# A two-layer recurrent and expert kernel: layer 0's experts in two groups, one matmul per spread, scans in place

## The chip, the cores and the metric

The kernel runs on one core of a Trainium2 chip. The metric is the device time of one execution, in microseconds (us), as the median of several runs. Engines are called PE (matrix multiply), PEld (its weight loads), DVE (vector), ACT (scalar), POOL (GpSimd) and SP (the queue that issues most DMAs).

## The reference

The input x is 8 sequences of 512 tokens of 128 numbers, all in float32. Each layer does `x = x + s * silu(ffn(norm(x)))`, where s is a recurrent branch.

- Layer 0: s is a decayed running sum over the tokens, mixed with the input, followed by projections with a sigmoid gate. The ffn is a shared expert plus 8 routed experts (128 to 512 to 128, ReLU), two per token.
- Layer 1: s is a state space model with 16 states for each of 128 channels (16 heads of 8 channels). The ffn is again 8 experts (exact GELU), two per token, followed by a layer norm.

```python
def step(h, inp):                      # layer 1, per token
    dt_t, B_t, C_t, x_t = inp
    A_bar = jnp.exp(dt_t[..., None] * A[None, :, None, :])
    h = A_bar * h + (dt_t * x_t)[..., None] * B_t[:, :, None, :]
    y_t = jnp.einsum('bhdn,bhn->bhd', h, C_t)
    return (h, y_t)
```

B and C are linear in the head's own 8 inputs, so all channels of a head share them.

## The kernel before

**Order.** `plan()` (L48) writes one list of stages by hand. Each engine walks that list and issues its own part of each stage, so every queue keeps the list's order, SP's, ACT's and POOL's DMAs included. Semaphores say when a part may run.

**Units.** The experts' work is cut into units (`units()`, L19): 16 "shared" units (the shared expert on 256 tokens) and "blocks" (up to 256 rows that go to one expert). A unit is two halves: `up` (L586, eight matmul records into PH) and, for the unit before it, `down` (L604, sixteen records into PY). `halves(n)` issues n halves. ACT evicts `up` (L783), DVE adds the bias in `take` (L1221), and ACT's queue stores a block's rows (`keep`, L733). For a block, SP fetches rows and weights (`fetch`, L457) into 3 and 4 buffers; PE turns the rows (`turn`, L539).

**Groups.** Sequences go in pairs. A pair is routed (`logits`, `route`, `rank`, `place`), and POOL writes its rows into DRAM by expert with 16 indirect DMAs (`scatter`, L981). `PAIRS` says which pairs make a group. When a group's pairs are scattered, `open` (L1155 on DVE, L449 on SP) makes its table and pads. Before, layer 0 is one group of four pairs (39 blocks) and layer 1 two groups of two pairs (23 blocks each): 85 blocks, 101 units. A sequence's results come back by 8 gathers on POOL (`gather`, L995), which wait for all blocks of the group.

**Stages of time.** In the head, eight shared units run while the four pairs are routed and scattered. Then come the 39 blocks. In the gap that follows the first sequences are gathered, finished (`weigh_a` to `x1`), normalised, transposed (`x1T`), and their step sizes and first sets made (`dt`, `soft`, `dtu`, `set`, `lo`). Six shared units run in the gap and two after it.

**The state loop.** 128 steps t (8 sequences b by 16 states n). `set` (L628) multiplies x1T with weights on PE, so that GM has eight states of B (s = 0, 1) or C (s = 2, 3) in the eight rows of each head; ACT writes its rounded high part `bch` (L853) and DVE the rest `bcl` (L1271). `spread` (L632) copies one state's row to all rows of its head with a 0/1 matrix, one matmul for the high and one for the low part: into one of two banks PB for B and into the one bank PC for C. DVE does three operations a step: `bx` multiplies u with PB in place (L1277), `scan` runs the recurrence from `abar` and PB into `hb` (L1284), `m` multiplies `hb` with PC (L1294). POOL adds that to y (`sum_state`, L1017). The order of one step is: scan t, m and sum of t - 1, some halves of units by `PACE[t]`, spread_c t, spread_b t + 2, bx t + 1, and then the other stages that `put` assigned to t: the other sequences' layer 0 ends, the routing of layer 1, gathers, and the ends of layer 1 (`chain2`). 48 units run in the loop. Spread_b waits for the scan that frees its bank (L641), spread_c for the m that frees PC (L649).

Of the kernel before, what the change touches and what calls it, by code (L numbers as in the profile page):

```python
# [3 lines left out]
PAIRS = [[0, 1, 2, 3], [], [0, 1], [2, 3]]  # L4
# [10 lines left out]
NS, HALF = 16, 8  # L15
# [3 lines left out]
def units():  # L19

    out = []
    for o in range(4):
        if o < 2:
            out += [("shared", *divmod(i, 2)) for i in (range(LEAD) if o == 0 else range(LEAD, 2 * B))]
        out += [("block", o, k) for k in range(BLOCKS[o])]
    return out
# [3 lines left out]
    "gather0": [22, 28, 34, 40],  # L30
    "chain": [2, 5, 28, 34, 40, 46],
# [4 lines left out]
    "single": 4,  # L36
}
PACE = "1" * 8 + "0" * 14 + "1" * 48 + "1211" * 9 + "1" * 40
# [6 lines left out]
ENDS = [LEAD + BLOCKS[0], 16 + sum(BLOCKS[0:2]), 16 + sum(BLOCKS[0:3]), 16 + sum(BLOCKS)]  # L45


def plan():  # L48
# [62 lines left out]
    def mix(b):  # L111
# [5 lines left out]
    go(("rank", 0, 0), ("place", 0, 0), *scatters(0, 0)[0:3], ("logits", 1), ("xT", 0), ("stats", 2), ("power", 2),  # L117
       *scatters(0, 0)[3:], ("xT", 1), ("route", 1), ("rank", 0, 1), ("place", 0, 1), ("norm", 1), ("load", 3))
    halves(1)
    for stages in (  # L120
            [*mix(0), *scatters(0, 1)[0:3]], [("r_in", 0), ("stats", 3), ("power", 3)], [("v_in", 0), *scatters(0, 1)[3:]],
            [*mix(1)], [("xT", 2), ("rows", 2), ("nT", 4)], [("nT", 5), ("r_in", 1)], [("logits", 2)], [("route", 2), ("v_in", 1)],
            [("rank", 0, 2), ("place", 0, 2), *scatters(0, 2), ("xT", 3)], [("norm", 2), *mix(2)], [("r_in", 2)],
            [("v_in", 2), ("rows", 3), ("nT", 6)], [("nT", 7), *mix(3)], [("logits", 3), ("route", 3)]):
# [56 lines left out]
    def step_sizes(b):  # L181
        put(max(AT["dt"][b - 1], turned[b]),
            [[("dt", b)], [("soft", b), ("set", b, 0)], [("lo", b, 0)], [("set", b, 2), ("dtu", b)], [("lo", b, 2)]])

    for b in range(B):
        put(b * NS, [[("set", b, 1)], [("lo", b, 1), ("set", b, 3)], [("lo", b, 3)]])
    put(0, chain(1)[2:])
    turned, stored = {0: 0, 1: 6}, {0: 0, 1: 5}
    for b in range(1, B):
        if b >= 2:  # L190
            t = AT["chain"][b - 2]
            if b >= 4:
                put(AT["gather0"][b - 4], [gathers(0, b)[0:2], gathers(0, b)[2:4]])
            put(max(t - 2, stored[b - 2]), [[("x_load", b)]])
            turned[b] = put(t, chain(b))
            stored[b] = turned[b] - 1
        if b >= 2:
            step_sizes(b - 1)
    step_sizes(B - 1)
    t = 0  # L200
    for p in range(NP):
        t = put(max(AT["route1"][p], turned[2 * p + 1], t - 3), [[("logits1", p)], [("route1", p)], [("gate", p)]])
        t = put(t, [[("weight1", p), ("rank", 1, p)], [("place", 1, p)]])
        t = put(t, [scatters(1, p)[2 * i:2 * i + 2] for i in range(4)])
# [63 lines left out]
def run(nc, ctx, dram):  # L268
# [36 lines left out]
    mask_h, wset, wt = sb("mask_h", [P, P]), sb("wset", [P, 4, P]), sb("wt", [P, P])  # L305
    pick = sb("pick", [P, HALF, P], F32R)
# [25 lines left out]
    key, prob = sb("key", [P, JJ, E]), sb("prob", [P, JJ, E])  # L332
# [7 lines left out]
    rank, sl = sb("rank", [P, JJ, E]), sb("sl", [P, LP * JJ * K, E])  # L340
    slotf = [sb(f"slotf{i}", [P, NP, JJ * K]) for i in range(2)]
# [6 lines left out]
    le, lenb, ek, sub = sb("le", [1, NB, E]), sb("lenb", [1, NB, E]), sb("ek", [1, NB]), sb("sub", [1, NB])  # L348
# [13 lines left out]
    bch, bcl = sb("bch", [P, 4, S], F32R), sb("bcl", [P, 4, S], F32R)  # L362
# [5 lines left out]
    picks = abar[:, 2:4, :].rearrange("p k (m n) -> p (k m) n", n=P)  # L368
# [29 lines left out]
    set_hi = sem("set_hi")  # L398
# [45 lines left out]
    def _(sp):  # L444
# [12 lines left out]
        def fetch(m):  # L457
            _, o, k = UNITS[m]
            q = ORD[m]
            if k == 0:  # L460
                sp.wait_ge(spare_out, 16 * len(OPENED))
                sp.wait_ge(pad_out, 16 * E * (NTH[o] + 1))
                for i in range(2):
                    sp.wait_ge(scattered[i], 16 * JJ * K * ((o // 2 * NP + PAIRS[o][-1] + 2 - i) // 2))
# [9 lines left out]
            sp.dma_start(wst[q % WST][:, :], dram["ew1" if layer0(m) else "ew2"][ew]).then_inc(w_in[q % WST], 16)  # L474

# [18 lines left out]
        sp.dma_start(mask_h[:, :], dram["ws"][0]).then_inc(cst1_in, 16)  # L494
        sp.dma_start(wset[:, :, :], dram["ws"][1:5].rearrange("k p n -> p k n")).then_inc(cst1_in, 16)
# [17 lines left out]
    def _(pe):  # L513
# [118 lines left out]
        def spread(n, s, bank, done):  # L632
            pe.matmul(bank[:, :], pick[:, n % HALF, :], bch[:, s, :], start=True, stop=False)  # L633
            pe.matmul(bank[:, :], pick[:, n % HALF, :], bcl[:, s, :], start=False, stop=True).then_inc(done, 1)  # L634

        def spread_b(t):
            b, n = divmod(t, NS)
            if n % HALF == 0:
                pe.wait_ge(gm_taken, GM_USE["set", b, n // HALF] + 1)
            if t >= 2:  # L640
                pe.wait_ge(scan_made, t - 1)  # L641
            spread(n, n // HALF, PB[t % 2], b_done)

# [66 lines left out]
    def _(act):  # L710
# [336 lines left out]
    def _(dve):  # L1047
# [107 lines left out]
        def table(layer, g):  # L1155
# [9 lines left out]
            step(dve.tensor_tensor(lenb[:, :, :], le[:, :, :], nb[0:1, None, :].to_broadcast([1, NB, E]), ALU.mult))  # L1165
            step(dve.tensor_reduce(sub[:, :], lenb[:, :, :], AX.X, ALU.add))
# [102 lines left out]
        def set_low(b, s):  # L1269
            dve.wait_ge(set_hi, GM_SETS[b, s] + 1)  # L1270
            dve.tensor_tensor(bcl[:, s, :], GM[:, :], bch[:, s, :].bitcast(F32), ALU.subtract).then_inc(gm_taken, 1)  # L1271

        def state_in(t):
# [51 lines left out]
        for stage, *a in PLAN:  # L1325
# [29 lines left out]
            elif stage == "take":  # L1355
                if a == [LEAD]:
# [3 lines left out]
                    dve.tensor_tensor(wt[:, :], PB[0][:, 0:P], mask_h[:, :], ALU.mult)  # L1360
                    dve.tensor_tensor(wset[:, :, :], wset[:, :, :], mask_h[:, None, :].to_broadcast([P, 4, P]),
# [30 lines left out]
def lay_out(i):  # L1392
# [16 lines left out]
    def experts(*names):  # L1409
# [63 lines left out]
```

## Time and profile before

| what | us |
|---|---|
| median of 3 runs (989.15 to 995.64) | 989.76 |
| the profiled execution | 990.79 |
| its span, first to last instruction | 988.7 |

The profile is one execution. An engine's busy time leaves out register, semaphore and DMA-issuing instructions. Matmuls are pipelined: the length of one record holds latency, so the pitch from start to start tells what one costs. "PEclk" is the clock that TensorE was granted, as a share of full speed.

### The profile page before, as it was taken

Reading aid. Unit: us, or ns where it says so; the run is one execution under the profiler, and the core shown is the slowest. Engines: PE = TensorE matmul, PEld = TensorE weight load, DVE = VectorE, ACT = ScalarE, POOL = GpSimd, SP = SyncE. Lnnn points to the kernel's source line nnn. Section 1 sums busy time; section 2 is a strip of 40 time slices with the busy share of each in tenths; the row PEclk is TensorE's granted clock in tenths of the full one; section 3 lists DMA queues with packets and bytes.
Section 4 is the critical chain, followed back from the end, with each engine's and each line's share of the span. In section 5 each row is a group of like instructions: output and inputs, shape, how many; then the busy total and the mean of one; then the engine's idle time right before and its main releaser. Section 6 shows DMA issues by size and latency. Waiting matters only on the chain.

```text
span 988.7 us, 13309 instructions
## 1 busy us (share of the span) xinstructions
PE 720.1 (73%) x3772; PEld 591.9 (60%) x3772; DVE 616.5 (62%) x1383; ACT 460.3 (47%) x957; POOL 437.3 (44%) x405
## 2 busy tenths in 40 slices
PE   3877639999996666584359688986999879886321
PEld 3766528999995444353147577765777657763210
DVE  5645424411111499867657689686786997987884
ACT  1424115555553661512426573572585684773112
POOL 2566630000005643645755532655546645335772
PEclk9789559999998796665679868898999998999555
DMA  5201243777752110101144333333545454421112
GB/s 149 70 38 43 82 138 115 239 234 223 236 179 70 51 36 21 41 14 56 62 144 141 100 109 99 111 112 107 163 142 167 133 153 131 155 73 32 28 45 66
DMA packets 73694, 106.51 MB, mean 108 GB/s; under 512 B 9875, under 2 KB 58517, under 8 KB 73622
## 3 DMA queue, kind: packets, MB, share of 16 engines
q1 hardware_dynamic: 41618, 72.20, 24.0%
q0 software_dynamic: 8192, 16.79, 5.4%
q10 hardware_dynamic: 23812, 16.68, 5.2%
q8 instruction: 31, 0.51, 0.2%
q14 instruction: 41, 0.34, 0.1%
HBM read 78.37 MB, written 27.26 MB: 107 GB/s over the span
## 4 chain that ended last, share of the span: by engine, by line
PE 34%; POOL 21%; issue 19%; DVE 15%; ACT 6%; DMA 2%; SPq 1%; ACTq 1%; DVEq 0%; POOLq 0%
PE PH L601 12%; PE PY L611 11%; POOL rows_in L991 11%; POOL y L1024 4%; POOL abar L1013 3%; ACT abar L863 2%; DVE hb L1294 2%; POOL xin L1013 2%; DVE hb L1284 2%; PE GX L526 1%; PE PC L633 1%; DVE PB L1277 1%; DVE st L1057 1%; PE GM L630 1%; PE PC L634 1%
## 5 line engine op out<-in xcount | busy, mean ns | idle before, releaser
L1024 POOL TENSOR_TENSOR y<-y,hb 128x512 f32<-128x512 f32 x120 | 154.7, 1289 | 153.6 <-DVE hb L1294 150.9
L783 ACT ACTIVATE hid<-PH,wst 128x256 f32<-128x256 f32 x340 | 140.6, 471 | 128.0 <-PE PH L601 126.2
L601 PE MATMUL PH<-xgT,wst 128*128 128x256 f32 x680 | 173.6, 401 | 6.8 <-ACT xgT L769 6.7
L611 PEld LDWEIGHTS PY<-wst,hid 128*128 128x128 f32 x1360 | 166.4, 197 | 10.9 <-issue 7.8
L611 PE MATMUL PY<-wst,hid 128*128 128x128 f32 x1360 | 170.2, 280 | 0.8 <-DVE yb L1221 0.8
L633 PE MATMUL PC<-bch,pick 128*128 128x512 f32 x128 | 75.5, 590 | 127.6 <-DVE hb L1294 127.2
L991 POOL DMA_INDIRECT rows_in<-xr,slot x128 | 128.0, 1000 | 83.4 <-issue 65.6
L1284 DVE TENSOR_TENSOR_SCAN hb<-abar,PB 128x512 f32<-128x512 f32 x128 | 155.3, 1213 | 9.7 <-POOL y L1024 8.5
L601 PEld LDWEIGHTS PH<-xgT,wst 128*128 128x128 f32 x680 | 132.8, 202 | 32.0 <-issue 14.4
L1221 DVE TENSOR_TENSOR yb<-PY,wst 128x256 f32<-128x256 f32 x85 | 35.8, 421 | 140.8 <-PE PY L611 140.7
L633 PEld LDWEIGHTS PC<-bch,pick 128*128 128x128 f32 x128 | 28.5, 223 | 155.4 <-DVE hb L1294 126.8
L1013 POOL DMA_INDIRECT xin<-rows_out,yslot x96 | 93.5, 974 | 51.5 <-issue 49.5
L1013 POOL DMA_INDIRECT abar<-rows_out,yslot x32 | 31.7, 990 | 185.8 <-DMA rows_out<-yb 168.8
L1294 DVE TENSOR_TENSOR hb<-hb,PC 128x512 f32<-128x512 f32 x120 | 79.5, 662 | 24.8 <-PE PC L634 24.8
L633 PE MATMUL PB<-bch,pick 128*128 128x512 f32 x128 | 58.8, 459 | 2.1 <-DVE hb L1284 2.1
L634 PE MATMUL PC<-bcl,pick 128*128 128x512 f32 x128 | 58.7, 458 | 0.0
L634 PE MATMUL PB<-bcl,pick 128*128 128x512 f32 x128 | 57.9, 452 | 0.0
L526 PE MATMUL GX<-ident,xg 128*128 128x128 f32 x170 | 35.0, 290 | 31.3 <-DMA xg<-rows_in 31.3
L853 ACT ACTIVATE bch<-GM 128x512 fp32r<-128x512 f32 x32 | 19.0, 594 | 73.2 <-PE GM L630 73.1
L526 PEld LDWEIGHTS GX<-ident,xg 128*128 128x128 f32 x170 | 24.9, 150 | 42.5 <-DMA xg<-rows_in 33.6
L611 PE MATMUL PY<-sw,hid 128*128 128x128 f32 x256 | 36.6, 304 | 17.0 <-DVE sy L1221 17.0
L611 PEld LDWEIGHTS PY<-sw,hid 128*128 128x128 f32 x256 | 35.5, 219 | 18.5 <-issue 18.0
(198 smaller groups left out, 1167.8 us busy)
## 6 DMA issues: line engine op xcount, KB each, us to landing
wst<-in_ew SPq DMA_DIRECT2D x85, 578.0 KB, 4.0
xg<-rows_in SPq DMA_DIRECT2D x85, 128.0 KB, 3.1
rows_out<-yb ACTq DMA_DIRECT2D x85, 128.0 KB, 3.2
rows_in<-zero SPq DMA_DIRECT2D x27, 128.0 KB, 1.7
rows_in<-xr,slot POOLq DMA_INDIRECT x128, 2.2
xres<-in_x ACTq DMA_DIRECT2D x8, 256.0 KB, 2.9
x<-xres ACTq DMA_DIRECT2D x8, 256.0 KB, 2.3
xf<-x SPq DMA_DIRECT2D x8, 256.0 KB, 4.0
```

The lines of the kernel that those rows point to most:

```text
L526: last = pe.transpose(bank[:, j * P:(j + 1) * P], src[:, j0 + j, :], ident[:, :])
L601: last = pe.matmul(PH[h][:, i * BLOCK:(i + 1) * BLOCK], w_first(w, 2 * h + i), x, start=True, stop=True)
L611: last = pe.matmul(PY[:, j * P:(j + 1) * P], hid[m % 2][c][:, j * P:(j + 1) * P], w_second(w, c), start=c == 0, stop=c == C - 1)
L633: pe.matmul(bank[:, :], pick[:, n % HALF, :], bch[:, s, :], start=True, stop=False)
L634: pe.matmul(bank[:, :], pick[:, n % HALF, :], bcl[:, s, :], start=False, stop=True).then_inc(done, 1)
L783: last = act.activation(hid[m % 2][c][:, :], PH[h][:, i * BLOCK:(i + 1) * BLOCK], ACT.Relu if layer0(m) or m not in ORD else ACT.Gelu, bia ...
L991: pool.indirect_dma_start(xg_row[:, :], bass.IndirectOffsetOnAxis(ap=slot[layer][:, p, at:at + 1], axis=0), rows_of[:, c, :], None).then_i ...
L1013: pool.indirect_dma_start(yt[i][:, k, c, :], None, yg_row[o][:, :], bass.IndirectOffsetOnAxis(ap=yslot[layer][:, p, at:at + 1], axis=0)).t ...
L1024: pool.tensor_tensor(y[b % 2][:, :], y[b % 2][:, :], hb[t % HST][:, :], ALU.add).then_inc(y_sum, 1)
L1221: dve.tensor_tensor(out, PY[:, 0:BLOCK].rearrange("p (j d) -> p j d", j=BT), b_second(weights(m))[:, None, :].to_broadcast([P, BT, P]), AL ...
L1284: dve.tensor_tensor_scan(hb[t % HST][:, :], abar[:, t % AST, :], PB[t % 2][:, :], 0.0, ALU.mult, ALU.add).then_inc(scan_made, 1)
L1294: dve.tensor_tensor(out[:, :], hb[t % HST][:, :], PC[:, :], ALU.mult).then_inc(m_made, 1)
```

## The change

- `PAIRS` splits layer 0 into two groups of two pairs. The blocks become 4 x 23 = 92, the units 108. The eight last shared units now come behind layer 0's second group. The plan's head routes two pairs, and pairs 2 and 3 are routed, with sequences 3 to 7 mixed, between the halves of the first group's blocks. One block of the second group comes before the gap and six in it; its other 16, the eight shared units and layer 1's 46 blocks run in the loop. `AT` and `PACE` are set anew.
- B and C are packed by four states: wset makes GM's upper and lower 64 rows hold four states of each head, ACT and DVE write their high and low parts to one tile `hl`, and SP copies with four DMAs (`pack`) so that a tile of `bc` has the high parts in 64 partitions and the low parts in the other 64. One matmul spreads both. `hl` is one buffer: ACT's next `set_high` waits for the pack before it.
- `bx` writes to `hb` in SBUF and `scan` runs in place there. `bx` now waits for POOL's sum that frees `hb` (it was the scan), and spread_b waits for `bx` (it was the scan).
- Small tiles share space (`prob`, `lenb`, `mask_h`, `picks`), and layer 1's `weigh_second` waits for `xo_made`.

```diff
-PAIRS = [[0, 1, 2, 3], [], [0, 1], [2, 3]]
+PAIRS = [[0, 1], [2, 3], [0, 1], [2, 3]]
...
-    "gather0": [22, 28, 34, 40],
-    "chain": [2, 5, 28, 34, 40, 46],
-    "route1": [4, 9, 40, 52],
-    "dt": [11, 24, 40, 56, 72, 88, 104],
-    "gather1": [76, 80, 86, 92, 113, 117, 121, 126],
-    "chain2": [82, 86, 92, 98, 117, 122, 126, 130],
+    "gap": 8,
+    "scatter": [2, 2, 1, 2],
+    "gather0": [38, 41, 46, 51],
+    "chain": [2, 6, 40, 44, 50, 56],
+    "route1": [6, 12, 50, 60],
+    "dt": [9, 22, 40, 56, 72, 88, 104],
+    "gather1": [84, 88, 92, 96, 116, 119, 122, 125],
+    "chain2": [88, 92, 96, 100, 120, 123, 126, 129],
...
-PACE = "1" * 8 + "0" * 14 + "1" * 48 + "1211" * 9 + "1" * 40
+PACE = "1211" * 19 + "1212" * 20
...
+    go(("rank", 0, 1), ("place", 0, 1), *scatters(0, 1), ("open", 0, 0), ("xT", 0), ("stats", 2), ("power", 2), ("xT", 1), ("norm", 1), ("load", 3))
     for stages in (
...
+            [*mix(0)], [("r_in", 0)], [("v_in", 0), ("stats", 3), ("power", 3)], [*mix(1)], [("xT", 2), ("r_in", 1)],
+            [("v_in", 1)], [("weight", 0), ("yslot", 0, 0)], [("weight", 1), *mix(2)], [("r_in", 2)], [("v_in", 2), ("xT", 3)]):
         go(*stages)
         halves(1)
     upto(2 * LEAD)
...
     begin(0)
...
+    for stages in (
+            [*mix(3)], [("rows", 2), ("nT", 4)], [("norm", 2), ("nT", 5), ("r_in", 3)], [("v_in", 3)], [("logits", 2)], [("route", 2)],
+            [("rank", 0, 2), ("place", 0, 2), *scatters(0, 2)], [("xT", 4)], [*mix(4)], [("r_in", 4)], [("v_in", 4), ("rows", 3)],
+            [("nT", 6), ("xT", 5)], [("nT", 7)], [("logits", 3)], [("route", 3)],
+            [("rank", 0, 3), ("place", 0, 3), *scatters(0, 3)], [("norm", 3)], [("open", 0, 1)], [*mix(5)], [("r_in", 5)],
+            [("v_in", 5), ("xT", 6)], [*mix(6)], [("r_in", 6)], [("v_in", 6), ("xT", 7)], [*mix(7)], [("r_in", 7)], [("v_in", 7)],
+            [("weight", 2)], [("weight", 3)], [("yslot", 0, 1)]):
         go(*stages)
-        halves(2)
-    upto(2 * ENDS[0])
-    halves(2)
-    take(ENDS[0])
+        halves(1)
+    begin(1)
+    upto(2 * ENDS[0] + 2)
     go(*gathers(0, 0), *gathers(0, 1), ("x_load", 0), ("x_load", 1))
-    halves(6)
+    halves(AT["gap"])
...
+        def pack(b, s):
+            sp.wait_ge(gm_taken, GM_USE["set", b, s] + 1)
+            if b >= 1:
+                sp.wait_ge(c_done if s >= 2 else b_done, (b - 1) * NS + HALF * (s % 2 + 1))
+            for h in range(2):
+                for k in range(2):
+                    sp.dma_start(bc[k * P // 2:(k + 1) * P // 2, 2 * s + h, :].bitcast(F32),
+                                 hl[h * P // 2:(h + 1) * P // 2, k, :].bitcast(F32)).then_inc(packed[s], 16)
...
         def spread(n, s, bank, done):
-            pe.matmul(bank[:, :], pick[:, n % HALF, :], bch[:, s, :], start=True, stop=False)
-            pe.matmul(bank[:, :], pick[:, n % HALF, :], bcl[:, s, :], start=False, stop=True).then_inc(done, 1)
+            pe.matmul(bank[:, :], pick[:, n % SET, :], bc[:, s, :], start=True, stop=True).then_inc(done, 1)
...
             if t >= 2:
-                pe.wait_ge(scan_made, t - 1)
+                pe.wait_ge(bx_made, t - 1)
...
         def set_high(b, s):
             act.wait_ge(gm_done, GM_USE["set", b, s] + 1)
-            if b >= 1:
-                done = c_done if s >= 2 else b_done
-                act.wait_ge(done, (b - 1) * NS + HALF * (s % 2 + 1))
-            act.activation(bch[:, s, :], GM[:, :], ACT.Identity).then_inc(set_hi, 1)
+            if GM_SETS[b, s]:
+                before = next(k for k in GM_SETS if GM_SETS[k] == GM_SETS[b, s] - 1)
+                act.wait_ge(packed[before[1]], 64 * (before[0] + 1))
+            act.activation(hl[:, 0, :], GM[:, :], ACT.Identity).then_inc(set_hi, 1)
...
-            dve.tensor_tensor(PB[t % 2][:, :], u[b % 2][:, :], PB[t % 2][:, :], ALU.mult).then_inc(bx_made, 1)
+            if t > HST:
+                dve.wait_ge(y_sum, sums_to(t - HST))
+            dve.tensor_tensor(hb[t % HST][:, :], u[b % 2][:, :], PB[t % 2][:, :], ALU.mult).then_inc(bx_made, 1)
...
-            dve.tensor_tensor_scan(hb[t % HST][:, :], abar[:, t % AST, :], PB[t % 2][:, :], 0.0,
+            dve.tensor_tensor_scan(hb[t % HST][:, :], abar[:, t % AST, :], hb[t % HST][:, :], 0.0,
                                    ALU.mult, ALU.add).then_inc(scan_made, 1)
```

## Rows read from the trace of the kernel before

**Rows 1.** Stretches: us; busy us (count) of PE, PEld, DVE, ACT, POOL; clock, DMA.

```profile
0.00:145.00 145.00, 87.77 (x487) 78.79 (x488) 68.16 (x309) 41.84 (x95) 77.58 (x77) 0.77 0.25 82
145.00:300.00 155.00, 153.84 (x1064) 142.75 (x1064) 34.50 (x85) 83.51 (x203) 0.00 (x0) 0.99 0.66 203
...
346.00:955.00 609.00, 445.01 (x2070) 344.95 (x2070) 482.94 (x912) 305.04 (x595) 317.30 (x287) 0.82 0.31 96
```

**Rows 2.** POOL in order of time, the head: first and last of 64 scatters.

```profile
31.03 1.19 POOL L991 DMA_INDIRECT rows_in<-xr,slot  x1 [17.02 <-DVE slot L1153]
...
38.56 2.96 POOL L967 TENSOR_TENSOR rstdp<-varp,half 128x16 f32<-128x16 f32 x1
...
133.50 0.96 POOL L991 DMA_INDIRECT rows_in<-xr,slot  x1 [0.30 <-issue]
```

**Rows 3.** L601's records of blocks: ns min/median/max, first and last start.

```profile
L601 PE MATMUL PH<-xgT,wst x680: 377/379/774, 147.7 to 886.6; 128*128 128x256 f32 x170
```

**Rows 4.** PE in order of time, two blocks of layer 0 (start us, us).

```profile
184.66 1.89 PE L601 MATMUL PH<-xgT,wst 128*128 128x256 f32 x8
...
188.39 1.89 PE L601 MATMUL PH<-xgT,wst 128*128 128x256 f32 x8
```

**Rows 5.** The chain that ended last, around the end of layer 0's blocks.

```profile
300.18 0.43 DVE yb L1221
...
300.63 1.76 DMA rows_out<-yb
```

**Rows 6.** L1284, the scans: ns min/median/max, first and last start, us.

```profile
L1284 DVE TENSOR_TENSOR_SCAN hb<-abar,PB x128: 1202/1210/1221, 346.0 to 952.2; 128x512 f32<-128x512 f32 x128
```

**Rows 7.** Stretches of 16 steps (columns as in rows 1): t from 0, 80, 96, 112.

```profile
345.90:418.40 72.50, 44.46 (x172) 31.59 (x173) 65.86 (x145) 31.46 (x63) 33.44 (x30) 0.76 0.10 32
...
746.80:823.40 76.60, 63.65 (x346) 52.45 (x345) 66.06 (x119) 51.61 (x108) 45.21 (x42) 0.96 0.51 150
823.40:892.70 69.30, 60.20 (x334) 49.97 (x333) 59.03 (x91) 44.86 (x87) 22.30 (x19) 0.98 0.35 108
892.70:955.00 62.30, 28.64 (x77) 15.38 (x75) 54.12 (x85) 15.31 (x32) 43.41 (x40) 0.68 0.14 36
```

**Rows 8.** Groups of instructions: busy us, mean ns, idle before (us) and releaser.

```profile
L1024 POOL TENSOR_TENSOR y<-y,hb 128x512 f32<-128x512 f32 x120 | 154.7, 1289 | 153.6 <-DVE hb L1294 150.9
...
L1294 DVE TENSOR_TENSOR hb<-hb,PC 128x512 f32<-128x512 f32 x120 | 79.5, 662 | 24.8 <-PE PC L634 24.8
...
L1277 DVE TENSOR_TENSOR PB<-tr,PB 128x512 f32<-128x512 f32 x64 | 44.0, 688 | 0.0
...
L1221 DVE TENSOR_TENSOR yb<-PY,wst 128x256 f32<-128x256 f32 x85 | 35.8, 421 | 140.8 <-PE PY L611 140.7
```

**Rows 9.** PE in order of time, the spreads of one step.

```profile
746.81 0.39 PE L633 MATMUL PB<-bch,pick 128*128 128x512 f32 x1
...
747.04 0.39 PE L634 MATMUL PB<-bcl,pick 128*128 128x512 f32 x1
...
747.27 1.89 PE L601 MATMUL PH<-xgT,wst 128*128 128x256 f32 x8
```

**Rows 10.** All engines in order of time: DVE beside a sum on POOL.

```profile
477.28 0.69 DVE L1262 TENSOR_TENSOR parts<-parts,e 128x512 f32<-128x512 f32 x1
...
478.01 1.93 DVE L1265 TENSOR_TENSOR dif<-parts,ln 128x512 f32<-128x512 f32 x1
478.09 1.28 POOL L1024 TENSOR_TENSOR y<-y,hb 128x512 f32<-128x512 f32 x1
```

**Rows 11.** DMA issues: count, KB each, median us to landing.

```profile
wst<-in_ew SPq DMA_DIRECT2D x85, 578.0 KB, 4.0
...
rows_in<-zero SPq DMA_DIRECT2D x27, 128.0 KB, 1.7
```

**Rows 12.** DVE's two longest waits in the loop: us in total, times, longest us.

```profile
DVE yb L1221 <- PE PY L611: 33.4, 19, 4.1
DVE hb L1294 <- PE PC L634: 24.8, 10, 11.4
```

More of the change, by code:

```diff
@@ L14 @@
 WROW = 2 * C * P + C + P
-NS, HALF = 16, 8
+NS, HALF, SET = 16, 8, 4
 LN_EPS, RMS_EPS, SUM_EPS, TEMP = 1e-5, 1e-8, 1e-6, 0.9
@@ L22, in units @@
     for o in range(4):
-        if o < 2:
-            out += [("shared", *divmod(i, 2)) for i in (range(LEAD) if o == 0 else range(LEAD, 2 * B))]
+        shared = {0: range(LEAD), 2: range(LEAD, 2 * B)}.get(o, ())
+        out += [("shared", *divmod(i, 2)) for i in shared]
         out += [("block", o, k) for k in range(BLOCKS[o])]
@@ L44 @@
 ORD = {m: i for i, m in enumerate(m for m, u in enumerate(UNITS) if u[0] == "block")}
-ENDS = [LEAD + BLOCKS[0], 16 + sum(BLOCKS[0:2]), 16 + sum(BLOCKS[0:3]), 16 + sum(BLOCKS)]
+ENDS = [LEAD + BLOCKS[0]] + [2 * B + sum(BLOCKS[:o + 1]) for o in (1, 2, 3)]
 def plan():
@@ L116, in plan @@
     halves(2)
-    go(("rank", 0, 0), ("place", 0, 0), *scatters(0, 0)[0:3], ("logits", 1), ("xT", 0), ("stats", 2), ("power", 2),
-       *scatters(0, 0)[3:], ("xT", 1), ("route", 1), ("rank", 0, 1), ("place", 0, 1), ("norm", 1), ("load", 3))
+    go(("rank", 0, 0), ("place", 0, 0), *scatters(0, 0)[0:3], ("logits", 1), *scatters(0, 0)[3:], ("route", 1))
     halves(1)
+    go(("rank", 0, 1), ("place", 0, 1), *scatters(0, 1), ("open", 0, 0), ("xT", 0), ("stats", 2), ("power", 2), ("xT", 1), ("norm", 1), ("load", 3))
     for stages in (
[L121 to L124, printed above, removed]
+            [*mix(0)], [("r_in", 0)], [("v_in", 0), ("stats", 3), ("power", 3)], [*mix(1)], [("xT", 2), ("r_in", 1)],
+            [("v_in", 1)], [("weight", 0), ("yslot", 0, 0)], [("weight", 1), *mix(2)], [("r_in", 2)], [("v_in", 2), ("xT", 3)]):
         go(*stages)
@@ L192, in plan @@
             if b >= 4:
-                put(AT["gather0"][b - 4], [gathers(0, b)[0:2], gathers(0, b)[2:4]])
+                put(AT["gather0"][b - 4], [[s] for s in gathers(0, b)])
             put(max(t - 2, stored[b - 2]), [[("x_load", b)]])
-            turned[b] = put(t, chain(b))
+            stages = chain(b)
+            if b in (2, 3):
+                stages = stages[0:4] + stages[5:6] + [stages[6] + stages[7]]
+            turned[b] = put(t, stages)
             stored[b] = turned[b] - 1
@@ L203, in plan @@
         t = put(t, [[("weight1", p), ("rank", 1, p)], [("place", 1, p)]])
-        t = put(t, [scatters(1, p)[2 * i:2 * i + 2] for i in range(4)])
+        w = AT["scatter"][p]
+        t = put(t, [scatters(1, p)[w * i:w * i + w] for i in range(8 // w)])
         for g in range(2):
@@ L397, in run @@
     ln_made, dt_made, u_made, abar_made = sem("ln_made"), sem("dt_made"), sem("u_made"), sem("abar_made")
-    set_hi = sem("set_hi")
+    set_hi, packed = sem("set_hi"), [sem(f"packed{i}") for i in range(4)]
     b_done, c_done, bx_made, scan_made, m_made, y_sum = (
@@ L504, in _ @@
                 fetch(*a)
+            elif stage == "lo":
+                pack(*a)
             elif stage == "f_load":
@@ L1226, in weigh_second @@
             dve.wait_ge(weighed, r + 1)
+            if layer and b >= 2:
+                dve.wait_ge(xo_made, b - 1)
             rows_of = yt[gathered(r)[0]]
@@ L1414, in lay_out @@
     head = np.repeat(np.arange(HEADS), D_HEAD)
-    place = np.tile(np.arange(D_HEAD), HEADS)
     same_head = head[:, None] == head[None, :]
+    own = (np.arange(P) // SET % HEADS)[:, None] == head[None, :]
     first, rows_of = np.asarray(FIRST[0:4]), np.asarray(ROWS)
```

69 lines of the change are left out of this document (35 added, 34 removed).

## The prediction

> **What bounds the kernel now.** I read the stretches by stage first, then, stage by stage, the view that says what ends last there. The span of 988.7 us falls into a head (to about 145), layer 0's blocks (to 300), a gap (to the first scan at 346), the state loop (to 955) and a tail.
>
> In the head PE is busy 87.8 of 145 us and POOL 77.6 [rows 1]. POOL sets its end: its 64 scatters run from 31.0 to 134.5 without a longer pause [rows 2], and the first block's matmul starts at 147.7 [rows 3]. The blocks are the opposite: POOL does nothing, DVE 34.5 us, PE all of the time [rows 1], at 3.73 us a block (184.66 to 188.39) [rows 4]. The last block's result leaves at 300.6 [rows 5], 45.4 us before the first scan [rows 6]; of that stretch most is a serial chain over all engines.
>
> The loop is the longest stage, 609 us, and no engine fills it: DVE is busy 482.9 (79%), PE 445.0 [rows 1]. In the first half DVE waits for PE: for the spread of C 24.8 us in 10 waits, for `down` 33.4 us in 19 [rows 12]. Late in the loop, where blocks flow evenly, DVE is the fullest: 66.1 of 76.6 us, 59.0 of 69.3 and 54.1 of 62.3 [rows 7]. So the loop's floor is DVE's work, and what stands above it is waiting.
>
> **The change part by part.**
>
> *Head.* Half of the scatters go behind the start of the blocks. From 31.0 to 134.5 less two power operations of 3 us [rows 2], a scatter costs 97.5/64 = 1.52 us; 32 of them end at 31.0 + 48.8 = 80. From the last scatter to the first block's matmul it took 147.7 - 134.5 = 13 us [rows 2, 3]; I take 12, since no projection stands before it now. The eight shared units must be through by then as well: PE's own queue (16 halves at 1.87, and half of the routing) needs about as long. The first block starts at 92, not 147.7.
>
> *First group.* 23 blocks at 3.73 are 86 us [rows 4]. Between their halves now stand the routing of two pairs and the mixing of five sequences. Price: in the head PE was busy 88 us, of which 8 shared units are 30; the other 58 are four pairs' routing and most mixing, half of it 29 us [rows 1]. That is the lower end. The upper end adds half of the head's 57 us of PE idle, since the new stages alternate PE, ACT and DVE like those did: 57 us. I take 46, nearer to the upper end, because each stage has one half beside it (1.87 us) where a routing on DVE is longer. The group ends at 92 + 86 + 46 = 224 (207 to 235), not 300.6.
>
> *Gap.* 45.4 us as before, with blocks in place of shared units, and two packs. No row shows a copy from SBUF to SBUF; the nearest are 1.7 us for 128 KB and 4.0 for 578 KB to landing [rows 11], plus four issues. A pack costs between nothing (if it lands under other work) and some 8 us (behind a weight load); I take 4. The first stands before spread_b 0 and `lo` 0,2, which DVE has in front of `bx` 0; the second ends about 3 us after the first scan could feed `m`. Together 7. The first scan is at 224 + 45.4 + 7 = 276, against 346.
>
> *Loop, PE.* A step loses two of four spread matmuls, of pitch 0.23 us [rows 9]: 128 x 0.46 = 59 us. Against it stand 70 units instead of 48: 22 x 3.73 = 82 us [rows 4]. PE goes from 445 to 468 us of work, spread evenly and no longer starved in the first half. Both waits of [rows 12], 58 us, should shrink by more than half.
>
> *Loop, DVE.* 482.9 [rows 1] plus 22 takes of 0.42 = 9.2, minus 128 x 0.026 for `bx`, which then has the form of `m` (0.662 against 0.688) [rows 8]: 489 us.
>
> *Scan in place.* This looks free: the scan's length is 1.2 us in every row, also where POOL was adding beside it [rows 6]. But then its second input was in PSUM. DVE operations with two SBUF inputs behave otherwise: `dif<-parts,ln` took 1.93 us instead of 0.69 for the same shape, with POOL's sum of 1.28 beside it [rows 10]; it waited for the whole sum. In the new kernel every scan has two SBUF inputs, and every step has a sum on POOL, 1.28 us, that starts as soon as `m` is done. Behind `m` DVE first does `bx`, 0.61 us of pitch, and in a bare step meets the sum with 1.28 - 0.61 = 0.67 us left. A take or any other operation between takes this to 0.25 or nothing. Bounds: nothing, and 1.28 a step. I take half of the steps as bare: 0.33 a step, 42 us in all.
>
> The Trainium skill says this as a rule (SBUF — State Buffer, Who interferes with whom): a vector instruction with two SBUF inputs and a GpSimd instruction that reads SBUF exclude each other for the whole instruction, and issue order decides who waits. The trace agrees (1.93 us against 0.69). By that rule the in-place scan costs DVE time; without it the sum below would be 42 us lower.
>
> *Loop, idle.* In four stretches without starved blocks DVE was idle 6.6, 10.5, 10.3 and 8.2 us per 16 steps [rows 7], 71 over 128. The packs wait in SP's queue behind fetches, but sets are made two or more steps before their first spread: nothing, as long as that lead holds. So the loop is 489 + 42 + 72 = 603 us, where it was 609: fuller by 22 units, yet hardly shorter.
>
> *Tail.* 988.7 - 955 = 33.7, unchanged. Seven more blocks need no time of their own; their 26 us are in the 82.
>
> **Sum.** 276 + 603 + 34 = 913 us of span. The profiled execution was 990.8, 2.1 above its span, and its median 1.0 lower: 914 us.
>
> **The rivals.**
>
> *The lock costs nothing visible.* POOL may run late behind its gathers, so that a sum starts only after the scan has the port, or the delay may fall into time in which DVE would wait anyway. For it: no scan of before was ever delayed [rows 6]; against it: POOL's sums mostly follow `m` at once, having waited 151 of 154 us for it [rows 8]. Then 914 - 42 = 872 us.
>
> *Packs in the way.* `hl` is one buffer, so ACT stops at each set until the pack of the set before has landed, and hidden activations queue behind it, and PE's `down` behind these. The price is at most 30 sets x 4 = 120 us; if half is not covered, 914 + 60 = 974 us. For it: SP also carries the fetches; against it: sets stand about two steps (8 us) apart.
>
> *Slower than before: the lock at its full length.* If each scan meets a whole sum, and each late scan makes the next sum late in turn, DVE needs 489 + 128 x 1.28 = 653 us, with 72 idle 725, and the end is at 276 + 725 + 34 + 1 = 1036 us. It outweighs the earlier start from a delay of (680 - 489 - 72)/128 = 0.93 us a step, 680 being a loop that ends where it did. For it: 1.93 us in [rows 10] is a whole sum. Against it: `bx`, with one SBUF input, always stands between.
>
> **How the numbers follow.** Forecast 914 us, chance 0.58, its own range 885 to 945 (first group 29 to 57, delay 0.15 to 0.5 a step). Lock invisible, 872: 0.20. Packs in the way, 974: 0.15, of which 0.03 within 1% and 0.02 above. Lock in full, 1036: 0.07, spread so that 0.05 is slower, 0.01 same, 0.01 faster. A measurement of this kernel can tell about 1% (10 us) from no change. Faster: 0.58 + 0.20 + 0.10 + 0.01 = 0.89; same 0.04; slower 0.07. For the range I go from 862 (lock invisible, and 10 us less in the first group) to 965, which leaves out about 0.09 above and 0.08 below and within the cases.
>
> **What would show it.** First block matmul near 92, first scan near 276, 23 blocks between 92 and 224; L1284's median still 1.21 but its mean near 1.54 us, with lengths up to 2.5; the waits for spread C and `down` under 30 us together; DVE over 85% of the loop. I would be wrong if the first scan came after 300, if the scans' mean stayed at 1.21 (rival one) or passed 2.1 (the slower one), or if `set_high` waited more than 30 us in total for packs.

## The result, and the profile after

The changed kernel takes 960.6 us (median of 4 runs, 957.8 to 964.5) against 989.5 us before: a ratio of 0.970, 95% interval 0.966 to 0.973. That is 29 us less, where the prediction said 75 less. The stretches by stage, with the columns of [rows 1], here head, first group, gap, loop and tail:

```profile
0.00:93.90 93.90, 61.46 (x334) 55.59 (x334) 51.92 (x234) 29.34 (x67) 45.48 (x45) 0.87 0.33 107
93.90:224.00 130.10, 121.02 (x847) 112.00 (x847) 48.04 (x168) 67.48 (x162) 31.72 (x32) 0.97 0.58 187
224.00:273.30 49.30, 29.62 (x139) 22.85 (x137) 13.68 (x36) 23.12 (x51) 31.20 (x32) 0.73 0.47 145
273.30:920.10 646.80, 462.12 (x2375) 369.85 (x2374) 508.74 (x931) 338.09 (x690) 340.38 (x283) 0.84 0.44 134
920.10:955.90 35.80, 4.08 (x10) 2.27 (x10) 19.09 (x46) 7.89 (x20) 15.37 (x14) 0.50 0.21 61
```

Everything ahead of the loop came nearly as worked out, and the first scan stands 73 us earlier than before. The cut at 224.0 is the forecast's end of the first group. The group's last result left somewhat earlier, as the chain of the changed kernel shows (compare [rows 5]):

```profile
220.05 5.14 DMA rows_out<-yb
```

The loop gave 38 of them back: 646.8 us, not 609.0 [rows 1]. DVE is busy 508.7 of it and idle 138.1. The records by line, for the first block ([rows 3]) and the scans ([rows 6]), show the start and the scans' new spread of lengths:

```profile
L624 PE MATMUL PH<-xgT,wst x736: 377/379/767, 93.9 to 834.3; 128*128 128x256 f32 x184
...
L1308 DVE TENSOR_TENSOR_SCAN hb<-abar,hb x128: 1209/1218/2861, 273.3 to 917.3; 128x512 f32<-128x512 f32 x128
```

The groups of instructions, which answer to [rows 8] (the gather, L1035, has no row there):

```profile
L1046 POOL TENSOR_TENSOR y<-y,hb 128x512 f32<-128x512 f32 x120 | 156.5, 1305 | 178.8 <-DVE hb L1318 176.0
...
L1308 DVE TENSOR_TENSOR_SCAN hb<-abar,hb 128x512 f32<-128x512 f32 x128 | 179.3, 1401 | 1.1
...
L1035 POOL DMA_INDIRECT xin<-rows_out,yslot x96 | 105.3, 1096 | 53.2 <-issue 49.7
...
L1318 DVE TENSOR_TENSOR hb<-hb,PC 128x512 f32<-128x512 f32 x120 | 79.4, 662 | 17.2 <-PE PC L656 17.2
```

The median scan is nearly as long as before (1218 against 1210 ns) and the mean 1401 ns, so a minority of scans is long. In order of time, 47 of the 128 scans ran beside a sum on POOL, and 34 of these took over 1.3 us, on average 0.69 us more than the median. No scan that met no sum took over 1.28 us. The waits of DVE in the loop ([rows 12]), and under them two of ACT (us in total, times, longest):

```profile
DVE yb L1243 <- PE PY L634: 40.1, 28, 5.9
DVE z L1253 <- ACT xin L822: 32.1, 9, 9.1
DVE hb L1303 <- POOL y L1046: 20.1, 7, 5.7
DVE hb L1318 <- PE PC L656: 17.2, 6, 8.4
DVE hl L1295 <- ACT hl L875: 9.8, 8, 2.5
...
ACT xin L822 <- DMA xin<-rows_out,yslot: 39.4, 5, 13.6
ACT hl L875 <- DMA bc<-hl: 36.9, 9, 9.9
```

The copies of the packs, as in [rows 11], land after 2.7 us each. Four make a pack, and the first pack took 4.7 us from its first issue to its last landing, where the forecast took 4 for a whole pack:

```profile
bc<-hl SPq DMA_DIRECT2D x128, 128.0 KB, 2.7
```

The longest wait of before, for `down`, did not shrink but grew, from 33.4 to 40.1 us. Two others now stand beside it: for gathered rows (DVE behind ACT, ACT behind POOL's gathers) and for POOL's sums of y. The stretches show where the idle time lies. The steps t from 0, 80, 96 and 112 are those of [rows 7]; the last row here is the middle, t = 16 to 79:

```profile
273.30:350.80 77.50, 62.31 (x340) 51.75 (x340) 67.71 (x152) 48.92 (x106) 24.65 (x20) 0.89 0.55 163
...
694.20:776.10 81.90, 68.31 (x389) 57.43 (x387) 66.83 (x102) 53.20 (x110) 48.39 (x41) 0.94 0.57 170
776.10:852.70 76.60, 56.84 (x299) 46.10 (x300) 69.71 (x112) 48.22 (x98) 30.27 (x26) 0.88 0.49 147
852.70:920.10 67.40, 24.06 (x46) 9.83 (x44) 54.47 (x81) 13.18 (x28) 45.95 (x39) 0.53 0.17 46
...
350.80:694.20 343.40, 250.60 (x1306) 204.74 (x1305) 250.01 (x488) 174.57 (x348) 191.11 (x160) 0.87 0.43 133
```

The same middle of the kernel before:

```profile
418.40:746.80 328.40, 248.06 (x1147) 195.55 (x1146) 237.96 (x476) 161.90 (x309) 173.04 (x158) 0.80 0.34 106
```

The four outer stretches leave DVE 9.8, 15.1, 6.9 and 12.9 us idle, 45 in all, close to the 36 of before. The middle half leaves 93.4, and before it left 90.4: that idle time stayed, though more blocks now flow through it. This one subtraction was not made in the prediction. DVE's longest waits in the middle, first before, then after, show that the idle time kept its size but not its makers:

```profile
DVE hb L1294 <- PE PC L634: 23.5, 9, 11.4
DVE yb L1221 <- PE PY L611: 18.9, 12, 3.8
DVE bcl L1271 <- ACT bch L853: 13.0, 8, 3.3
```

```profile
DVE yb L1243 <- PE PY L634: 22.8, 16, 5.9
DVE hb L1303 <- POOL y L1046: 19.5, 6, 5.7
DVE z L1253 <- ACT xin L822: 18.5, 4, 9.1
DVE hb L1318 <- PE PC L656: 10.0, 2, 8.4
```

Of the 90.4 us of before, the two waits that the forecast named, for C and for `down`, held 42.4.

How a wait for sums comes about, POOL shows at one place in the middle, in order of time (start us, us, then engine and line):

```profile
433.04 1.29 POOL L1046 TENSOR_TENSOR y<-y,hb 128x512 f32<-128x512 f32 x1
434.49 0.99 POOL L1013 DMA_INDIRECT rows_in<-xr,slot  x1 [0.17 <-issue]
435.78 1.60 POOL L1013 DMA_INDIRECT rows_in<-xr,slot  x1 [0.30 <-issue]
439.24 0.96 POOL L1013 DMA_INDIRECT rows_in<-xr,slot  x1 [1.86 <-issue]
440.50 0.95 POOL L1013 DMA_INDIRECT rows_in<-xr,slot  x1 [0.30 <-issue]
441.47 4.84 POOL L1046 TENSOR_TENSOR y<-y,hb 128x512 f32<-128x512 f32 x3
449.15 1.27 POOL L1046 TENSOR_TENSOR y<-y,hb 128x512 f32<-128x512 f32 x1 [2.83 <-DVE hb L1318]
```

and DVE at the same time:

```profile
436.53 0.66 DVE L1318 TENSOR_TENSOR hb<-hb,PC 128x512 f32<-128x512 f32 x1
442.89 0.69 DVE L1303 TENSOR_TENSOR hb<-rin,PB 128x512 f32<-128x512 f32 x1 [5.70 <-POOL y L1046]
443.61 1.64 DVE L1308 TENSOR_TENSOR_SCAN hb<-abar,hb 128x512 f32<-128x512 f32 x1
```

Four scatters stand in POOL's queue ahead of three sums. The sums fall behind until none of the four buffers `hb` is free, so `bx` waits 5.7 us, and the scan and `m` behind it wait too. The scan that then runs beside the three sums takes 1.64 us. Some microseconds later POOL has caught up and waits for `m` again. That is why POOL, with 176.0 us of waits for `m`, looks harmless in an average, as it did with 150.9 in [rows 8].

### The profile page after: what moved, and what is told of

Its sections match the earlier page's. It is cut to its first block, busy times and chain, and to the rows that moved or that the text cites. A ratio compares the mean times of both kernels' runs of the same rounds, so it can differ in the third digit from the quotient of the medians.

```text
span 956.0 us, 13578 instructions
## 1 busy us (share of the span) xinstructions
PE 678.3 (71%) x3700; PEld 562.6 (59%) x3700; DVE 641.5 (67%) x1411; ACT 465.9 (49%) x987; POOL 464.1 (49%) x405
## 4 chain that ended last, share of the span: by engine, by line
PE 32%; DVE 20%; POOL 16%; issue 15%; ACT 9%; DMA 4%; SPq 2%; ACTq 1%; DVEq 0%; POOLq 0%
PE PH L624 10%; PE PY L634 10%; POOL y L1046 5%; POOL rows_in L1013 4%; POOL xin L1035 3%; POOL abar L1035 3%; DVE hb L1308 2%; DVE hb L1318 2%; PE GX L549 2%; ACT abar L885 2%; DVE hb L1303 2%; DMA bc<-hl 2%; PE GM L606 2%; PE GM L590 1%; DVE st L1079 1%
## 5 line engine op out<-in xcount | busy, mean ns | idle before, releaser
L1046 POOL TENSOR_TENSOR y<-y,hb 128x512 f32<-128x512 f32 x120 | 156.5, 1305 | 178.8 <-DVE hb L1318 176.0
L624 PE MATMUL PH<-xgT,wst 128*128 128x256 f32 x736 | 201.0, 422 | 26.0 <-ACT xgT L791 23.4
L624 PEld LDWEIGHTS PH<-xgT,wst 128*128 128x128 f32 x736 | 153.1, 215 | 59.5 <-issue 37.0
L1308 DVE TENSOR_TENSOR_SCAN hb<-abar,hb 128x512 f32<-128x512 f32 x128 | 179.3, 1401 | 1.1
L656 PE MATMUL PC<-bc,pick 128*128 128x512 f32 x128 | 71.4, 558 | 115.4 <-DVE hb L1318 111.4
L1035 POOL DMA_INDIRECT xin<-rows_out,yslot x96 | 105.3, 1096 | 53.2 <-issue 49.7
L656 PEld LDWEIGHTS PC<-bc,pick 128*128 128x128 f32 x128 | 27.5, 214 | 138.5 <-DVE hb L1318 113.8
L1318 DVE TENSOR_TENSOR hb<-hb,PC 128x512 f32<-128x512 f32 x120 | 79.4, 662 | 17.2 <-PE PC L656 17.2
L1035 POOL DMA_INDIRECT abar<-rows_out,yslot x32 | 32.0, 999 | 74.4 <-DMA rows_out<-yb 58.1
L656 PE MATMUL PB<-bc,pick 128*128 128x512 f32 x128 | 57.3, 449 | 2.3 <-DMA bc<-hl 2.3
L1303 DVE TENSOR_TENSOR hb<-rin,PB 128x512 f32<-128x512 f32 x64 | 43.4, 678 | 11.8 <-POOL y L1046 11.8
L1303 DVE TENSOR_TENSOR hb<-tr,PB 128x512 f32<-128x512 f32 x64 | 43.4, 679 | 8.3 <-POOL y L1046 8.3
L805 ACT ACTIVATE hid<-PH,sw 128x256 f32<-128x256 f32 x64 | 26.4, 472 | 44.1 <-PE PH L624 35.5
L885 ACT ACTIVATE abar<-vin,aneg 128x512 f32<-128x512 f32 x64 | 40.1, 715 | 2.6 <-DVE vin L1289 2.6
```

Source lines behind the costliest of these rows:

```text
L624: last = pe.matmul(PH[h][:, i * BLOCK:(i + 1) * BLOCK], w_first(w, 2 * h + i), x, start=True, stop=True)
L656: pe.matmul(bank[:, :], pick[:, n % SET, :], bc[:, s, :], start=True, stop=True).then_inc(done, 1)
L805: last = act.activation(hid[m % 2][c][:, :], PH[h][:, i * BLOCK:(i + 1) * BLOCK], ACT.Relu if layer0(m) or m not in ORD else ACT.Gelu, bia ...
L885: act.activation(abar[:, t % AST, :], dt[b % 2][:, :], ACT.Exp, scale=aneg[:, n:n + 1]).then_inc(abar_made, 1)
L1035: pool.indirect_dma_start(yt[i][:, k, c, :], None, yg_row[o][:, :], bass.IndirectOffsetOnAxis(ap=yslot[layer][:, p, at:at + 1], axis=0)).t ...
L1046: pool.tensor_tensor(y[b % 2][:, :], y[b % 2][:, :], hb[t % HST][:, :], ALU.add).then_inc(y_sum, 1)
```

## The experiments

All were timed in three rounds beside the kernel before, and each ratio is to it. It took 986.3 to 990.0 us there (medians), so a difference of two runs' times is known to some 4 us. "Loop" is here first to last scan, which in the changed kernel is 273.3 to 917.3, 644.0 us.

**The parts one at a time.** e1 has the two groups and the plan, with the spread and scan of before:

```diff
-            pe.matmul(bank[:, :], pick[:, n % SET, :], bc[:, s, :], start=True, stop=True).then_inc(done, 1)
+            pe.matmul(bank[:, :], pick[:, n % HALF, :], bch[:, s, :], start=True, stop=False)
+            pe.matmul(bank[:, :], pick[:, n % HALF, :], bcl[:, s, :], start=False, stop=True).then_inc(done, 1)
...
-            dve.tensor_tensor_scan(hb[t % HST][:, :], abar[:, t % AST, :], hb[t % HST][:, :], 0.0,
+            dve.tensor_tensor_scan(hb[t % HST][:, :], abar[:, t % AST, :], PB[t % 2][:, :], 0.0,
```

> The two groups and the new plan of the changed kernel, with the old spread (high and low part, two matmuls, no packs) and scans from PSUM. Theory P (the packs make ACT stop, and the scan's port costs DVE): no pack and no late scan, so the loop loses 37 us of ACT waits and 24 us of longer scans and the kernel takes 895 to 925 us. Theory M (the loop is bound by how PE's matmuls interleave with the steps): 59 us of PE work come back, 960 to 1000 us.

Measured 935.4 us, ratio 0.948 (0.944 to 0.952). e2 is the reverse: groups and plan of before, with packs and scans in place.

> The old groups and the old plan, with packed B and C, one matmul per spread and scans in place. Theory P: packs and port cost 30 to 60 us in the loop and the spared matmuls give little, as the loop of before mostly waits for other things: 990 to 1030 us. Theory M: 59 us less of PE work in the loop shorten it by 20 to 50 us: 940 to 970 us.

Measured 1020.8 us, ratio 1.033 (1.028 to 1.038). So the grouping with its plan alone is worth 52 us, and the other two parts together cost time in either plan: about 32 us in the old one and 22 to 25 in the new. e1 lies between its two expected ranges. Two waits of e2's loop, one of DVE and one of ACT, show where it lost; before, the first was 8.5 us and the second did not exist:

```profile
DVE hb L1295 <- POOL y L1038: 33.2, 11, 6.1
...
ACT hl L867 <- DMA bc<-hl: 51.2, 10, 10.1
```

**Which of the two costs.** e3 takes the changed kernel with `bx` and scan in PSUM (the edit of e1's last two lines; the wait for POOL's sum stands at the scan again, and spread_b waits for the scan); e4 gives `hl` a second buffer; e5 does both.

```diff
-            if GM_SETS[b, s]:
-                before = next(k for k in GM_SETS if GM_SETS[k] == GM_SETS[b, s] - 1)
+            if GM_SETS[b, s] >= 2:
+                before = next(k for k in GM_SETS if GM_SETS[k] == GM_SETS[b, s] - 2)
...
-            act.activation(hl[:, 0, :], GM[:, :], ACT.Identity).then_inc(set_hi, 1)
+            act.activation(hl[GM_SETS[b, s] % 2][:, 0, :], GM[:, :], ACT.Identity).then_inc(set_hi, 1)
```

> The changed kernel with bx back in PSUM and the scan reading it there; packs and groups stay. If the port's 24 us lie on the path: 930 to 940 us, and the scan's mean is 1.21 us again. If DVE fills the time with other waits: 950 to 960 us. If the earlier release of the bank PB by bx was worth more than the port costs: over 965 us.

> The changed kernel with two buffers hl, so that ACT waits for the pack before the last. Theory P: ACT's 37 us of waits for packs fall below 10 and the kernel takes 920 to 940 us. Theory M: ACT's waits fall too but the time stays at 950 to 962 us.

> The changed kernel with both undone: scan from PSUM and two buffers hl; the packs and the one matmul per spread stay. If the two costs (15 and 12 us alone) are separate, 928 to 936 us, level with the groups alone, so that the spared matmuls are worth nothing here. If the packs' DMAs and SP's queue cost more, 940 to 948 us. If the spared matmuls help once the costs are gone, under 925 us.

Measured 945.4 (ratio 0.953 to 0.965), 948.1 (0.957 to 0.967) and 927.6 us (0.932 to 0.944). From 960.6 down, the scan from PSUM is worth 15 us with one `hl` and 21 with two; the second `hl` 12 us with scans in place and 18 without. By the ratios to the kernel before, the four are 11, 24, 8 and 21 us. e3 and e4 each lie between the ranges expected of them, so neither part is the whole cost. The groups of e5 show what left DVE and POOL:

```profile
L1308 DVE TENSOR_TENSOR_SCAN hb<-abar,PB 128x512 f32<-128x512 f32 x128 | 155.3, 1214 | 16.9 <-POOL y L1046 15.8
...
L1035 POOL DMA_INDIRECT xin<-rows_out,yslot x96 | 93.6, 975 | 56.2 <-issue 52.8
```

The scans are 24.0 us shorter (179.3 - 155.3), and the 96 gathers 11.7 (105.3 - 93.6). e6 is e1 with the low part of B and C left out, which leaves one spread matmul and no packs.

```diff
-            pe.matmul(bank[:, :], pick[:, n % HALF, :], bch[:, s, :], start=True, stop=False)
-            pe.matmul(bank[:, :], pick[:, n % HALF, :], bcl[:, s, :], start=False, stop=True).then_inc(done, 1)
+            pe.matmul(bank[:, :], pick[:, n % HALF, :], bch[:, s, :], start=True, stop=True).then_inc(done, 1)
```

> The groups alone with the low part of B and C left out of the spread: one matmul per spread without any pack. It tells what the spared 256 matmuls (59 us of PE) are worth. If PE's work bounds the loop: 890 to 915 us. If the loop is bound by waits between engines in order: 928 to 937 us.

Measured 925.8 us (0.930 to 0.940), just under the range expected if waits bind the loop, and 10 us below e1, though PE's work in the loop fell by some 50 us. e5 stands 2 us above it. So the spared matmuls are worth about 10 us, and packs that nobody waits for cost nothing that shows. From e1 to the changed kernel the steps then are -10 (one matmul), +2 (packs), +20 (scan in place, e5 to e4) and +12 (one `hl`, e4 to the change), in all the 25 us between them, each step to the 4 us said above.

**Moving the late work.** e7 issues the gathers 2 to 10 steps earlier; e8 puts the take behind the scan and `m`.

```diff
-    "gather0": [38, 41, 46, 51],
+    "gather0": [28, 32, 44, 48],
...
-    "gather1": [84, 88, 92, 96, 116, 119, 122, 125],
+    "gather1": [81, 85, 89, 93, 114, 117, 120, 123],
```

> The changed kernel with its gathers put 3 to 10 steps earlier in layer 0 (steps 28, 32, 44, 48) and 2 to 3 steps earlier in layer 1; nothing else. If DVE's 32 us of waits for ACT's weighing, which waits for gathers, lie on the path: 930 to 940 us. If the time only moves to other waits, or POOL's sums come later for it: 952 to 965 us.

```diff
-        take(downs[0] // 2)
         go(("scan", t))
         if t > 0:
             go(("m", t - 1), ("sum", t - 1))
+        take(downs[0] // 2)
```

> The changed kernel with each step's take behind scan t and m t - 1 instead of ahead of them; nothing else. DVE waits 40 us in takes for the matmuls of down. If these waits hold up the recurrence because take stands first: 930 to 945 us. If PE, whose next down needs the take, loses as much: 955 to 970 us.

Measured 958.3 (0.963 to 0.973) and 957.6 us (0.961 to 0.976): neither is told apart from the changed kernel. The waits of DVE in e7:

```profile
DVE hb L1303 <- POOL y L1046: 47.5, 14, 7.3
DVE yb L1243 <- PE PY L634: 45.0, 29, 5.4
...
DVE z L1253 <- ACT xin L822: 7.3, 5, 3.1
```

and in e8:

```profile
DVE hb L1318 <- PE PC L656: 32.7, 18, 7.6
DVE yb L1243 <- PE PY L634: 27.0, 13, 5.9
```

e7 took 25 us from the wait for gathered rows and put 27 on the wait for sums. e8 took 13 from the wait for `down` and put 16 on the wait for C. Here a wait was moved, not removed: each queue keeps the order of the plan, and what goes forward in one pushes something else back.

**Room for the sums.** e9 is e1 with six buffers `hb`; e10 adds the gathers of e7.

```diff
-    WST, XST, AST, HST, YST = 4, 3, 12, 4, 4
+    WST, XST, AST, HST, YST = 4, 3, 12, 6, 4
```

> The groups alone with six buffers hb instead of four, so that DVE may run six steps ahead of POOL's sums. POOL's sums held DVE for only 6 us there: 925 to 935 us if these bursts are what delays it; no change (933 to 938 us) if the waits move on.

> The groups alone with six buffers hb and the gathers early as in the run with early gathers. There the 32 us of waits for gathers only became waits for POOL's sums; with six buffers DVE can run past these. If POOL's order is what the loop waits for: 900 to 920 us. If DVE then waits for PE or ACT instead: 928 to 938 us.

Measured 933.5 (0.935 to 0.952) and 924.6 us (0.926 to 0.940). Buffers alone gain 2 us, which is not told apart from nothing. With the early gathers beside them the gain over e1 is 11 us, clear of the noise, though it lies between e10's two expected ranges. In e10 DVE waits 12.0 us for gathered rows, where e9 has 38.3, and only 1.5 for sums: here the earlier gathers did not come back as waits for sums.

**Taking work away from one queue.** All three start from e5 and leave out part of the work. e11 leaves out POOL's 120 sums and the waits for them, e12 three of four matmuls of each `down`, e13 both.

```diff
-            elif stage == "sum":
-                sum_state(*a)
...
-            if t > HST:
-                dve.wait_ge(y_sum, sums_to(t - HST))
```

```diff
-            for c in range(C):
+            for c in range(1):
...
-                                 start=c == 0, stop=c == C - 1)
+                                 start=True, stop=True)
```

> The run with scan from PSUM and two buffers hl, with POOL's 120 sums of y left out (y keeps the first state's part alone). POOL loses 153 us of work in the loop and nothing waits for it any more. If POOL bounds the loop through its order: 870 to 900 us. If PE, DVE and ACT in their order do: 910 to 926 us.

> The run with scan from PSUM and two buffers hl, with three of four matmuls of every down left out (the experts' second product uses a quarter of the hidden values). PE loses 1.35 us a unit: 31 us in the first group's 23 blocks, 9 us in the gap's 7 and 95 us in the loop's 70. If PE's work holds the loop up: 800 to 840 us, more than the first group's share. If the loop waits for other things: the first group's 31 us, and at most 30 in the loop, 870 to 895 us.

> The kernel of e5 with both of the last two cuts: POOL's 120 sums of y are left out, and three of four matmuls of every `down`. Alone, the first made the loop 53 us shorter (870.7 to 877 in all, 111 us of DVE idle left in the loop, 44 of them waits for `down`), the second only 6. Theory (the loop's idle of DVE belongs to two queues that are late in turn, POOL's and PE's, so that relieving PE shows its worth only once POOL is relieved): first scan near 261 as with the short `down` alone, waits of DVE for `down` under 15 us, idle of DVE in the loop near the 72 us that the forecast used, so a loop of 453 + 72 = 525 us, and 261 + 525 + 38 = about 824 us. Rival (what is left after the sums is the chain of layer 0's ends, sets and packs through ACT): the loop stays within 15 us of 564 and the time is that minus the earlier first scan, 850 to 860 us.

Measured 872.6 (0.875 to 0.889), 913.1 (0.916 to 0.930) and 840.2 us (0.844 to 0.859). The stretch from first to last scan (columns as in [rows 1]), in e5:

```profile
272.60:889.70 617.10, 453.64 (x2377) 364.31 (x2375) 476.38 (x927) 336.65 (x685) 312.48 (x283) 0.85 0.47 140
```

in e11:

```profile
272.60:836.60 564.00, 445.85 (x2376) 359.82 (x2374) 453.32 (x928) 336.10 (x685) 162.61 (x166) 0.87 0.52 153
```

in e12:

```profile
260.70:872.10 611.40, 392.77 (x1525) 288.37 (x1523) 479.52 (x928) 337.13 (x685) 313.08 (x282) 0.78 0.48 141
```

and in e13:

```profile
262.90:806.60 543.70, 379.72 (x1524) 279.81 (x1522) 451.77 (x927) 336.26 (x685) 161.24 (x165) 0.81 0.53 158
```

| loop | us | DVE busy | DVE idle |
|---|---|---|---|
| e5 | 617.1 | 476.4 | 140.7 |
| e11, no sums | 564.0 | 453.3 | 110.7 |
| e12, short `down` | 611.4 | 479.5 | 131.9 |
| e13, both | 543.7 | 451.8 | 91.9 |

Without sums the loop is 53 us shorter: 30 of idle and 23 of DVE's own work. The wait for sums, 15.8 us in e5, is gone, and the wait for gathered rows fell from 39.5 to 20.1, which fits gathers that no longer stand behind sums. DVE's work shrank because it no longer meets the sums: `e<-e,parts` took 991 ns on average in e5's loop and 685 in e11's, while the scans stayed at 1214. 61 us less of PE work is worth 6 us with the sums there, and 20 us without them, so part of PE's lateness hides behind POOL's. e12 is slower than both its ranges: its first scan came 12 us earlier, not the 31 expected. e13 lies between its two expectations: 92 us of idle remain, not 72. DVE's longest waits in e13 name the rest:

```profile
DVE hb L1314 <- PE PC L656: 28.2, 11, 7.3
DVE z L1251 <- ACT xin L822: 25.6, 9, 5.9
DVE yb L1241 <- PE PY L634: 12.7, 10, 3.7
```

**Versions that compute the whole.** e14 is e5 with the gathers of e7; e15 is e10 with the take of e8.

> The kernel of e5 (scan from PSUM, two buffers hl) with the gathers early as in e7; it computes the reference. Theory (POOL has one queue, and an earlier gather only moves the delay from the waits for gathered rows to the waits for sums, as long as hb has four buffers): within 8 us of e5, 920 to 936 us. Rival (e7 gained nothing because its in-place scans slowed the indirect DMAs and held hb longer): as between e9 and e10, 9 us or more below e5, 910 to 919 us.

> The kernel of e10 (the two groups alone, the spread of before with two matmuls, scan from PSUM, six buffers hb, gathers early), with the take behind the scan and m as in e8. Theory (the take only swaps a wait for `down` against one for the spread of C): within 8 us of e10's 924.6 us. Rival (with POOL's sums no longer awaited, the later take is free): below 915 us.

Measured 918.9 (0.923 to 0.936) and 921.7 us (0.927 to 0.937). e14 is the fastest here, 7% below before and 42 us below the change. It lies 9 us under e5, where the theory allowed 8; the two intervals overlap (0.932 to 0.944 for e5), so this pair alone does not settle whether the early gathers gain there. e10 lies 9 us under e9 by the same edit, which speaks for a gain where the scan reads PSUM; in e7, with scans in place and one `hl`, there was none. e15 is as e10.

## Why the prediction was right outside the loop and wrong in it

- *Head, first group, gap: right.* First block at 93.9 (92 forecast), first group's last result at 220 (224), first scan at 273.3 (276). The 46 us of other work in the first group were a choice between bounds of 29 and 57; it took 40.
- *Loop, PE: right as work, not as time.* 462 us busy (468). The forecast gave the spared 59 us no price of its own but let PE be "no longer starved"; e6 prices them at 10 us.
- *Scan in place: right mechanism, too large.* The term was 42 us on DVE. The scans got 24.0 us longer, mean 1.40 us, not 1.54, and the longest 2.86. The size of a meeting was right, 0.69 us beside a forecast of 0.67; the count was not, 34 scans where half of 128 were taken. Undone, it gave 15 to 21 us. The Trainium skill's rule (SBUF — State Buffer, Who interferes with whom) that a vector instruction with two SBUF inputs contends with a GpSimd instruction that reads SBUF is borne out by the scans, 34 long ones beside sums and none in e5 with one input in PSUM, but no whole sum was lost in each step.
- *Loop, idle: the step that failed.* "In four stretches without starved blocks DVE was idle 6.6, 10.5, 10.3 and 8.2 us per 16 steps [rows 7], 71 over 128": measured 138.1. The four stretches were the ends of the loop; the middle half had 90.4 us of idle before and 93.4 after. The forecast laid that on starved blocks, and more blocks did not cure it. Nor did [rows 12] say so: they are of the whole loop, and of the 33.4 us for `down` only 6.8 lie in the first 64 steps. The runs show in its place that the idle time belongs to late queues. In e5, whose loop has 140.7 us of it, leaving out POOL's sums takes 30 us away (e11) and a short `down` 19 more (e13), 49 in all. How much of the 30 is due to bursts of scatters and gathers among the sums, and how much to the sums' own length, was not separated; the place shown above is one example. Of the 92 us left in e13, the longest waits are for C and for gathered rows; they were not taken apart further, and their cause stays open.
- *Packs: the rival was partly true.* The price of "nothing, as long as that lead holds" failed: ACT waited 36.9 us in the loop for `hl`, over the 30 set as a mark, and a second buffer gave 12 to 18 us. The rival's 60 us was too much.
- *Both waits to shrink by half: wrong.* 17.2 us for C, but 40.1 for `down`, 57.3 together, against 58.2.
- *Tail:* 35.8 (33.7).

By stage the miss is -2.7 ahead of the loop, +43.8 in it and +2.1 behind. In the loop DVE's work was 22 us less than forecast (508.7, not 489 + 42) and its idle time 66 more, so the scan's term, taken too large, hid part of the miss by luck.

## What to carry to other kernels

Subtract busy from length over every stretch of a loop, also those that have an excuse, before some are taken as typical. A queue that is idle on average can still be late: where one queue mixes fine-grained work that a loop needs at once with bursts that it needs later, price the burst against the buffers between, and expect that a reordering alone may only move the wait to the next queue (e7, e8); with more buffers it gained (e10). A smaller instruction count on an engine that is not the bound is worth little (here 10 us of 50) and is easily lost to the copy or the buffer that pays for it.

## What was not expected of the hardware

With scans in place POOL's indirect DMAs took longer: gathers 1096 ns each in the changed kernel and 1104 in e4, against 975 in e5, which scans from PSUM. The Trainium skill (SBUF — State Buffer, Who interferes with whom) infers that `tensor_tensor` does not hold up descriptor generation, since it takes only the read interface of the shared pair and descriptor generation needs the write interface. The 0.12 us per gather here speak against that for a scan with two SBUF inputs: of the changed kernel's 224 indirect DMAs of scatters and of these gathers, 42 took over 1.2 us, 32 of them beside a scan; in e5 it was 9, with 2 beside a scan. `bx`, which writes to SBUF with scans in place, is not the cause: no gather or scatter in the loop beside `bx` but without a scan took over 1.02 us.

PE's granted clock was 0.78 in e12's loop, where each `down` has a quarter of its matmuls, against 0.85 in e5's: with 61 us less of work the engine also ran at the lower of its two levels for more of the time.
